# Attention heads on TensorE: transposed halves through three PSUM banks in turn, contexts transposed back into the bank of the value sums

## What was changed

The two halves of all tiles go through banks 4, 5 and 7 in turn, where before the first half always had bank 4, and the second half bank 5, or 7 for tiles 3, 5 and 7. TensorE waits for the copy of the half three places before, where it waited for the copy of the same half of the tile before (for tiles 3, 5 and 7: of the tile two before, for the second half). Since two engines copy, the semaphores are now one per engine. The transposed contexts go into bank 6 and not 7, behind the first tile of a head and not behind the second; VectorE's reciprocal stands ahead of the first tile's copy and its multiplication behind it; the first value product of a head also waits for that multiplication.

```
-FAR_TILES = (3, 5, 7)
+PT_BANKS = (4, 5, 7)
+ACT_SAVES = [(t, half) for t in range(T) for half in range(2 if t in ACT_TILES else 1)]
+DVE_SAVES = [(t, 1) for t in range(T) if t not in ACT_TILES]
...
-        out_back = banks[:, 7, 0:QW].rearrange("p (i j w) -> p i j w", i=QW // P, j=QUADS)
+        out_back = banks[:, 6, 0:QW].rearrange("p (i j w) -> p i j w", i=QW // P, j=QUADS)
...
         def pt_bank(half, t):
 
-            return 4 if half == 0 else 7 if t in FAR_TILES else 5
+            return PT_BANKS[(2 * t + half) % 3]
+
+        def wait_half_saved(pe, u, t, half):
+
+            saves, saved = (ACT_SAVES, act_saved) if (t, half) in ACT_SAVES else (DVE_SAVES, dve_saved)
+            pe.wait_ge(saved, len(saves) * (u + 1) + saves.index((t, half)) + 1)
+
+        def wait_bank_free(pe, u, t, half):
+
+            if 2 * t + half >= 3:
+                wait_half_saved(pe, u, *divmod(2 * t + half - 3, 2))
+            else:
+                last = max(g for g in range(2 * T) if g % 3 == 2 * t + half)
+                wait_half_saved(pe, u - 1, *divmod(last, 2))
...
+                    if t == 0 and normalises:
+                        invert_sums(dve, u - 2)
                     if t not in ACT_TILES:
                         dve.wait_ge(pt_ready[1], T + T * u + t + 1)
                         nc.vector.tensor_copy(pts[parity][:, HALF:T, t * P:(t + 1) * P],
                                               banks[:, pt_bank(1, t), :].rearrange("p (k q) -> p k q", k=HALF))\
-                          .then_inc(pt_saved[1], 1)
-                    if t == 1 and normalises:
-                        invert_sums(dve, u - 2)
+                          .then_inc(dve_saved, 1)
+                    if t == 0 and normalises:
                         normalise(dve, u - 2)
...
-            def transposes(u, t, normalises):
+            def transposes(u, t):
                 pe.wait_ge(probs_ready, T * u + t + 1)
                 for half in range(2):
-                    if half == 1 and t in FAR_TILES:
-
-                        pe.wait_ge(pt_saved[half], T * u + t)
-                        if t == FAR_TILES[0] and normalises:
-                            pe.wait_ge(ctx_stored, u)
-                    else:
-                        pe.wait_ge(pt_saved[half], T * u + t + 1)
+                    wait_bank_free(pe, u, t, half)
...
                 if kt == 0:
-                    for half in range(2):
-                        pe.wait_ge(pt_saved[half], T * u + T + 1)
+                    pe.wait_ge(act_saved, len(ACT_SAVES) * (u + 2))
+                    pe.wait_ge(dve_saved, len(DVE_SAVES) * (u + 2))
                     pe.wait_ge(v_staged, u + 1)
                     pe.wait_ge(raw_saved, u + 1)
+                    pe.wait_ge(ctx_stored, u + 1)
...
-                    transposes(u, t, before >= 2)
-                    if t == 1 and before >= 2:
+                    transposes(u, t)
+                    if t == 0 and before >= 2:
                         back(pe, u - 2)
...
-            pe.wait_ge(pt_saved[1], T * U + 1)
             back(pe, U - 2)
```

More of the change, by code:

```diff
@@ L534, in layer_kernel @@
         pt_ready = [sem(f"pt_ready{i}") for i in range(2)]
-        pt_saved = [sem(f"pt_saved{i}") for i in range(2)]
+        act_saved, dve_saved = sem("act_saved"), sem("dve_saved")
         v_staged = sem("v_staged")
@@ L563, in back @@
             for i in range(QW // P):
-                last = nc.tensor.transpose(banks[:, 7, i * P:(i + 1) * P],
+                last = nc.tensor.transpose(banks[:, 6, i * P:(i + 1) * P],
                                            raw_ctx[:, i * P:(i + 1) * P], ident[:, :])
@@ L681, in _ @@
             dve.sem_inc(ctx_stored, 1)
+            dve.sem_inc(dve_saved, len(DVE_SAVES))
             for t in range(LEAD):
@@ L719, in head @@
                                        banks[:, pt_bank(half, t), :].rearrange("p (k q) -> p k q", k=HALF),
-                                       ACT.Copy).then_inc(pt_saved[half], 1)
+                                       ACT.Copy).then_inc(act_saved, 1)
             act.sem_inc(raw_saved, 1)
-            for i in range(2):
-                act.sem_inc(pt_saved[i], 1)
+            act.sem_inc(act_saved, len(ACT_SAVES))
             exponentials(0, 0, 0)
```

## The computation

```
x = _ln(src) * (1.0 + scale) + shift
q, k, v = (x @ W + b) for each, split into 16 heads          # (2, 16, 1024, 16)
scores = jnp.einsum('bhqd,bhkd->bhqk', q / math.sqrt(HEAD_DIM), k)
scores = scores + attention_bias                             # (2, 16, 1024, 1024) from memory
scores = jnp.where(src_mask, -jnp.inf, scores)
probs = jax.nn.softmax(scores, axis=-1)
ctx = jnp.einsum('bhqk,bhkd->bhqd', probs, v)
x = src + (ctx @ Wo + bo)
h = _ln(x) * g2 + beta2
return x + _gelu2(h @ W1 + b1) @ W2 + b2
```

## The kernel as it stood

| what | before |
|---|---|
| median of the runs | 745.57 us |
| profiled execution | 744.61 us |
| its span | 742.6 us |
| PE / DVE / ACT / POOL busy | 93% / 74% / 78% / 75% |
| 264 to 430 us: PE busy | 163.34 of 166.00 us |
| 264 to 430 us: DVE / ACT / POOL busy | 137.07 / 145.58 / 149.11 us |
| 264 to 430 us: granted TensorE clock, DMA share | 1.00, 0.90 |
| masked scores (tile 6) of two heads on end begin at | 352.58 and 369.06 us |

### One profiled run, no edit

The page is one execution under the profiler, slowest core; times in us unless marked ns, Lnnn a source line. Parts: engine busy times, 40 slices in busy tenths (PEclk is TensorE's granted clock), DMA queues, the critical chain, the costliest instruction groups (busy, mean ns, idle before and its releaser), DMA issues.

```text
span 742.6 us, 17378 instructions
## 1 busy us (share of the span) xinstructions
PE 688.9 (93%) x5640; PEld 466.0 (63%) x5640; DVE 546.1 (74%) x1005; ACT 575.8 (78%) x821; POOL 558.3 (75%) x290
## 2 busy tenths in 40 slices
PE   2788889999999999999999999999999997699997
PEld 1454556666666666666666666666666666579897
DVE  4775778888878788888788888888888868761331
ACT  2487778888888888888888888888888884891450
POOL 4007599988988998888989988889899846573470
PEclk9799999999999999999999999999999999799999
DMA  8975598998889898999888999888989840000001
GB/s 277 371 252 177 177 346 284 278 301 297 286 275 288 279 290 278 280 316 286 280 283 287 280 278 316 287 284 276 287 285 281 277 138 1 0 1 29 29 0 56
DMA packets 68441, 172.53 MB, mean 232 GB/s; under 512 B 9408, under 2 KB 26304, under 8 KB 68416
## 3 DMA queue, kind: packets, MB, share of 16 engines
q1 hardware_dynamic: 66304, 164.86, 69.3%
q10 hardware_dynamic: 1152, 4.19, 1.5%
q0 software_dynamic: 960, 3.15, 1.2%
HBM read 161.69 MB, written 10.49 MB: 232 GB/s over the span
## 4 chain that ended last, share of the span: by engine, by line
PE 81%; DVE 7%; POOL 4%; ACT 4%; issue 2%; DMA 1%; SPq 0%; DVEq 0%; ACTq 0%; POOLq 0%
PE banks L764 30%; PE banks L776 17%; PE banks L747 16%; PE banks L1164 6%; PE banks L1149 5%; POOL ring L624 3%; DVE big L673 3%; PE banks L744 2%; PE banks L520 2%; ACT ctx_all L947 1%; PE banks L564 1%; PE banks L238 1%; PE banks L495 1%; ACT unsplit L958 1%; DVE shift L1040 1%
## 5 line engine op out<-in xcount | busy, mean ns | idle before, releaser
L624 POOL TENSOR_TENSOR ring<-ring,neg_mask 128x1024 f32<-128x1024 f32 x224 | 472.5, 2148 | 57.0 <-DMA ring<-in_bias 56.8
L657 DVE CUSTOM_DVE_ANT_0 ring<-banks,ring 128x1024 f32<-128x1024 f32 x256 | 312.1, 1220 | 80.8 <-issue 59.2
L697 ACT ACTIVATE ring<-ring,neg_max 128x1024 f32<-128x1024 f32 x256 | 294.4, 1150 | 36.2 <-DVE neg_max L657 29.7
L764 PEld LDWEIGHTS banks<-ident,ring 128*128 128x128 f32 x2048 | 228.2, 140 | 96.3 <-issue 44.6
L764 PE MATMUL banks<-ident,ring 128*128 128x128 f32 x2048 | 276.5, 275 | 11.1 <-DVE big L673 6.0
L718 ACT ACTIVATE big<-banks 128x512 f32<-128x512 f32 x320 | 181.7, 588 | 33.2 <-PE banks L764 33.1
L747 PE MATMUL banks<-k_st,q_st 128*128 128x512 bf16 x512 | 153.2, 381 | 2.6 <-DVE big L477 1.1
L776 PE MATMUL banks<-big,v_st 128*32 128x256 f32 x2048 | 136.4, 385 | 0.0
L673 DVE COPY big<-banks 128x512 f32<-128x512 f32 x192 | 131.7, 686 | 2.5 <-PE banks L764 2.5
L776 PEld LDWEIGHTS banks<-big,v_st 128*32 128x32 f32 x2048 | 53.7, 109 | 43.5 <-issue 21.0
L747 PEld LDWEIGHTS banks<-k_st,q_st 128*128 128x128 bf16 x512 | 42.4, 98 | 50.8 <-DVE neg_max L657 24.3
(11 more groups left out here) (121 smaller groups left out, 543.4 us busy)
## 6 DMA issues: line engine op xcount, KB each, us to landing
ring<-in_bias SPq DMA_DIRECT2D x248, 512.0 KB, 4.5
q_st<-q_parts SPq DMA_DIRECT2D x64, 96.0 KB, 4.0
ring<-in_bias ACTq DMA_DIRECT2D x8, 512.0 KB, 16.4
k_st<-k_parts SPq DMA_DIRECT2D x64, 64.0 KB, 3.8
k_st<-k_parts SPq DMA_DIRECT2D x32, 96.0 KB, 3.8
ctx_all<-in_x SPq DMA_DIRECT2D x2, 1024.0 KB, 10.1
big<-in_mask SPq DMA_DIRECT2D x2, 1024.0 KB, 20.8
w<-in_W POOLq DMA_DIRECT2D x2, 1024.0 KB, 13.8
```

The lines of the kernel that those rows point to most:

```text
L624: pool.tensor_tensor(ring[:, t, :], ring[:, t, :], neg_mask[:, bass.ds(u // H, 1), t, :].rearrange("p o k -> p (o k)"), ALU.add).then_inc( ...
L657: nc.vector.tensor_tensor_reduce(out=ring[:, t, :], in0=banks[:, s:s + 2, :].rearrange("p b n -> p (b n)"), in1=ring[:, t, :], scale=-1.0, ...
L697: act.activation(ring[:, t, :], ring[:, t, :], ACT.Exp, scale=-1.0, bias=neg_max[:, parity, t:t + 1]).then_inc(probs_ready, 1)
L764: last = nc.tensor.transpose(banks[:, pt_bank(half, t), k * P:(k + 1) * P], ring[:, t, kt * P:(kt + 1) * P], ident[:, :])
```

## Timing with the edit

The edit saved 2.3% of the run time.

The kernel with the change took 728.90 us (727.74 to 729.85, four runs) against 746.11 us (745.43 to 747.33, four runs) before: a ratio of 0.9772, with a 95% interval of 0.9755 to 0.9789. That is 17.2 us less; the forecast was 4.6 us less. The profiled execution took 728.6 us, with a span of 726.6 us.

The account below looks back on a forecast made before the run. TensorE was taken to bound the head loop. Saving 0.19 us in some 30 heads gives 5.7 us at most; leaving off about a fifth gives 4.6 us less, 741.0 us, with a range from 739.0 to 745.3 us.

Parts of the forecast that it names:

- TensorE bounds the loop, at a granted clock of 1.00: Head loop, 264 to 430 us: TensorE is busy 163.34 of 166.00 us, at a granted clock of 1.00.
- About 0.26 us of a head are idle: TensorE in the head loop: about 0.26 us idle in each head of 16.48 us.
- The wait for VectorE's copy of the first tile costs 0.19 us a head: Second tile's second half: TensorE waits for VectorE's copy from shared bank 5, 32 times, 6.0 us in all.
- This was taken for all that the change removes: Whole head loop: only the wait for VectorE's copy was counted as saved, 0.19 us in some 30 heads.
- Moving the contexts' transpose costs nothing: Behind the first tile: raw copy ends at 361.99 us, the tile's transposes at about 362.29, so no loss.
- The value product just meets the multiplication: First value product of a head: multiplication handed over at 364.04 us, TensorE there at 364.05, so it just fits.
- The strongest way to a slower end: Three VectorE instructions take 0.35 us longer in a row; value product waits 0.16 us more in 30 heads, about 750.4 us.
- The first half at the border of two heads comes just in time: Border of two heads: the first half now waits for VectorE's last copy, claimed to be made just in time.

## Looking back

### Why the prediction was wrong

The kernel became faster, as forecast, but by 17.2 us (746.11 to 728.90 us) and not by 4.6, and the time lies far below the range's lower end of 739.0 us. The main cause of the measured outcome: TensorE, which bounds the loop over the heads, no longer waits inside a head for copies out of PSUM. With all old waits put back into the changed kernel a head took 16.21 us and not 15.81, and the kernel 738.12 us; so the dropped waits are worth 0.40 of the 0.67 us that a head lost. The rest is the moved transpose of the contexts (0.145 us a head: alone, in the kernel before, it gave 741.97 us against 745.79) and a quicker hand-over in the waits for ScalarE (0.125 us: swapping two waits in that last kernel gave 737.25 us). The split goes by this order of steps. The quicker hand-over is that of waits which the change then drops; as those waits stood in the kernel before, dropping them gave both parts, 0.52 us. The steps in turn:

- TensorE bounds the loop, at a granted clock of 1.00: right. The head got shorter by what TensorE no longer waited, and no engine's work changed.
- About 0.26 us of a head are idle (166.00 less 163.34 us in ten heads): this step failed, and with it the ceiling of the whole forecast. The head lost 0.67 us. PE's busy time ends at modelled ends that overlap the next instruction, so that short waits vanish in it: PE's busy sum itself fell from 688.9 to 679.0 us with the same 5640 matmuls. The starts tell it: 16.48 us between the same matmul of two heads, 15.81 after. The Trainium skill, in "Perfetto Trace Analysis", section "Identifying the Most-Contended Engine", says that matmul busy share is a poor measure of how near a kernel is to its limit, as pipelined matmuls look smaller in a trace, and advises the share of the peak FLOPs and the busy share of the weight loads. On the measure this trace agrees: from 264 to 430 us the weight loads were busy 104.19 us of 166 before and 111.22 after, while the matmuls' share moved from 98% to nearly 100% only. On the reason it differs: the matmuls' rows do not look too small here but too large, 0.27 us each where they start 0.11 us apart, and this is what hid the waits.
- The wait for VectorE's copy of the first tile costs 0.19 us a head: the right wait, mis-sized. The two groups of transposes started 0.81 us apart where 0.43 is the free pace, so it cost 0.38 us. With that wait alone put back, the changed kernel took 733.85 us and 16.045 us a head, 0.23 more.
- This was taken for all that the change removes: wrong. This is the step that failed, with the ceiling above: the waits of the first halves for ScalarE's copy of the tile before stood in the sum at nothing, without a reason. They held tile 7 by 0.24 us and tiles 1, 3 and 5 by 0.07 each. The profile called them "issue", or named the exponential that had long ended. With them alone put back into the changed kernel, a head took 15.935 us, 0.12 more; on top of the other wait they cost 0.165. It isn't more because at the border of two heads most of tile 7's loss was made good again, and because the waits put back had the quicker hand-over.
- Moving the contexts' transpose costs nothing: right, but it was more than that, a gain of 0.145 us. TensorE had been waiting at the second tile, and part of the transpose now fell into that time.
- The value product just meets the multiplication: right. The multiplication ended at 373.29 us, 0.21 us ahead. The strongest way to a slower end, three VectorE instructions that take longer in a row than their durations say, did not come: in the trace after they end 1.07 us behind the shift (372.22 to 373.29 us), where I had added up 1.17.
- The first half at the border of two heads comes just in time: optimistic. Sixteen halves over three banks make the last half of a head and the first of the next share bank 4, and TensorE now starts that half 0.66 us after the scores and not 0.44. That takes back nearly all that tile 7 gained.
- Given back and not foreseen: 2.9 us in the first head, where the bias comes late, TensorE stood 2.62 us in one piece at the new wait of the border, and the granted clock then fell to 0.50. With the old waits of the first halves put back this wait was there too (2.06 us), the clock stayed at 1.00, and the first head took 18.1 us, as in the kernel before; so the loss goes with the clock. It fell in the kernel with the two waits swapped as well. No run took this apart further.

The Trainium skill says in "Perfetto Trace Analysis", section "Matmuls", that independent groups should rotate through different PSUM banks, so that the copies out of one overlap the matmuls of the next. Here the rotation did pay, by the 0.40 us a head of the waits it allows to drop. The banks alone did not: with all old waits, a head took 16.21 us in the new banks and in the old ones.

What stays open: why the order of two waits changes the hand-over from 0.11 to 0.06 us. The Trainium skill, "Perfetto Trace Analysis", section "Identifying Dependency Chains", says that an instruction that waits on several engines may have instructions with further wait conditions put ahead of it. No run here shows that this is the cause. That a wait stands last isn't it: in the changed kernel the wait for VectorE's copy at the border of two heads stands second of two, and with all old waits put back the one for ScalarE's copy stands last of three, and both hand over in 0.05 us (370.85 to 370.90 us and 355.63 to 355.68 us).

### What to carry to other kernels

Size a wait on TensorE by the starts of the same matmul in two rounds of a loop, or of neighbouring groups against their free pace, and never by the idle column: here the idle column said 0.19 and 0.26 us where the starts said 0.38 and 0.67. Where the idle time of a row is put down to "issue", or the row names an instruction that has long ended, list all semaphores of that instruction and look which copy ended some 0.1 us before it. Of several waits ahead of one instruction try both orders: it costs nothing, and was worth 0.125 us in each head here, 3.8 us in thirty, in a kernel in which TensorE was the bound and stood at those waits.

### What the runs showed of the hardware

- Two semaphore waits ahead of TensorE's transposes, for ScalarE's exponential and for its copy, put the weight load 0.11 us behind the end of the copy in this order and 0.06 us in the other. A head got 0.125 us shorter by it, with such places at tiles 3, 5 and 7.
- Bank reuse as such was free: the same waits in banks 4, 5 and 7 in turn and in fixed banks gave 16.21 us a head each.
- In the first head of the changed kernel, where TensorE was busy for 0.74 of 4 us, the granted clock went from 1.00 to 0.50 (2.4 to 1.2 GHz), and transposes that take 1.04 us for eight took 1.91 to 1.94. Of eight kernels' traces three show such a fall there, and their first heads took 19.7 to 21.1 us against 18.1 to 18.2.
- The rows of matmuls that follow each other overlap: transposes of 0.27 us each start 0.11 us apart. TensorE's busy sum fell from 688.9 to 679.0 us with the same 5640 matmuls, as waits fell away.
